# A layer with modulated norms, sparse attention and experts: another order of loads, splits and index heads in its opening

## The diff under test

The loads come in another order: two modulation weights fewer ahead of the last index-query chunk, image 1 behind it, the query chunks behind that, two output chunks ahead of the zero fill of a scratch tensor and two behind it. Chunks 5 to 12 are split by ScalarE and VectorE: 5 to 8 between index heads of image 0, 9 to 12 behind heads 1 to 4 of the first stage, which are unrolled. Of the modulation, only the first two vectors are computed at the start; the other four run on TensorE behind the small projections of image 1, and the gates are finished behind the first head of the first stage, 512 columns at a time. The index heads of image 0 are no longer done in pairs: the projection of head `h + 1` is cut into three pieces that stand between the logits of head `h`. The statistics of image 1 come behind index head 1, its transposes behind head 3.

```diff
-        wm_b = wq[:].rearrange("p a h s -> p (a h s)").bitcast(F32).rearrange("p (m k n) -> p m k n", m=4, k=KT)
-        grow = probs[:, 0:1024]
-        gtmp = rl[:].rearrange("p a s -> p (a s)")
-        gabs = pT[:].rearrange("p a s -> p (a s)").bitcast(F32)[:, 0:1024]
-
-        GROW = {2: 0, 5: 1}
+        gate = {2: xr[0:B, 0, :], 5: gaB[0:B, :]}
+        twos, gabs = xr[0:B, 1, :], xr[0:B, 2, :]
...
+        def place(c):
+            return c % 4 if c < 9 else (1, 3)[(c - 9) % 2]
         def raw(c):
             n = SMALL if c == 0 else 2048
-            return stage[:, c % 4, 0:n]
+            return stage[:, place(c), 0:n]
         def chunk_in(c):
-            n = 0
-            for d in range(c % 4, c + 1, 4):
-                n += 16 * (4 if d == 0 else 1)
-            return n
+            return sum(16 * (4 if d == 0 else 1) for d in range(c + 1) if place(d) == place(c))
...
-        def heads(eng, body, between=None):
+        def heads(eng, body, between=None, chunk=None):
             body(0)
             if between:
                 between()
-            with eng.Fori(1, H) as h:
+            if chunk:
+                for h in range(1, 5):
+                    body(h)
+                    chunk(h + 8)
+            with eng.Fori(5 if chunk else 1, H) as h:
...
-        def pairs(eng, body, between):
-
-            body(0)
-            between()
-            with eng.Fori(2, H - 1, 2) as h:
-                body(h)
-
+        def opening(eng, head, more):
+            for h in range(H):
+                head(h)
+                if h in more:
+                    more[h]()
...
-                    if c < 9:
-                        sp.wait_ge(s["w_lo"], c - 3)
-                    else:
-                        sp.wait_ge(s["w_lo2"], c - 8)
+                    sp.wait_ge(s["w_lo"], 1 + max(d for d in range(c) if place(d) == place(c)))
...
-                dst = wm_a[:, i] if i < 4 else wm_b[:, i - 4]
+                dst = wm_a[:, i % 4]
+                if i >= 4:
+                    sp.wait_ge(s["mod_mm"], 1)
                 sp.dma_start(dst, wmod_d[:, m * D:(m + 1) * D].rearrange("(k p) n -> p k n", p=P)).then_inc(wm_in[m], 16)
             load_x(0)
@@ -296,23 +298,32 @@
             load_mod(1)
             for c in range(4):
                 load_chunk(c)
-            for m in ORDER[2:]:
-                load_mod(m)
+            load_mod(3)
+            load_mod(4)
+            load_chunk(4)
             load_x(1)
-            for c in range(4, NCH):
+            load_mod(2)
+            load_mod(5)
+            for c in range(5, 9):
                 load_chunk(c)
-            sp.wait_ge(s["g_ok"], 1)
-            for i in range(2):
-                sp.dma_start(g_d[i], grow[0:B, i * D:(i + 1) * D]).then_inc(s["g_st"], 16)
+            load_x(2)
+            load_chunk(9)
+            load_chunk(10)
             sp.wait_ge(s["zero_ok"], 1)
             for r0 in range(0, ROWS_, 4 * P):
                 n = min(4, (ROWS_ - r0) // P)
                 sp.dma_start(xs_d[r0:r0 + n * P].rearrange("(p r) n -> p r n", r=n),
                              zrow[:, None, :].to_broadcast([P, n, 2 * D])).then_inc(s["zero_st"], 16)
+            load_chunk(11)
+            load_chunk(12)
+            sp.wait_ge(s["g_ok"], 2)
+            for i, m in enumerate((2, 5)):
+                sp.dma_start(g_d[i], gate[m]).then_inc(s["g_st"], 16)
             sp.wait_ge(s["g_st"], 32)
             for b in range(B):
-                load_x(b + 2 if b < B - 1 else B + 2)
+                if b:
+                    load_x(b + 2 if b < B - 1 else B + 2)
...
-            pool.wait_ge(s["mod_mm"], 4)
-            for i, c in enumerate(range(5, NCH)):
-                pool.wait_ge(st_in[c % 4], chunk_in(c))
-                pool.tensor_scalar(raw(c), raw(c), SW, 1.0, ALU.mult, ALU.mult).then_inc(s["pscale"], 1)
-                pool.wait_ge(s["pscale"], 2 * i + 3)
-                pool.tensor_scalar(split_dst(c, HI), raw(c), 1.0, 1.0, ALU.mult, ALU.mult).then_inc(s["pscale"], 1)
-                pool.wait_ge(s["pscale"], 2 * i + 4)
-                pool.tensor_tensor(split_dst(c, LO), raw(c), split_dst(c, HI), ALU.subtract).then_inc(s["w_lo2"], 1)
...
+                if c == 9:
+                    act.wait_ge(s["mod_mm"], 4)
+                act.wait_ge(st_in[place(c)], chunk_in(c))
...
             ln_sd(0)
-            split_hi(0)
+            for c in range(3):
+                split_hi(c)
             ln_affine(0)
-            for c in range(1, 5):
-                split_hi(c)
-            ln_sd(1)
+            split_hi(3)
+            split_hi(4)
             kv_hi(0)
...
+            def opening_q(h):
+                bank, dst = QB[h % 2]
+                act.wait_ge(s["qi_mm"], h + 1)
+                act.activation(dst[:, HI, :], bank[:], ACT.Copy, scale=SQ / (SX * SW)).then_inc(s["qi_hi"], 1)
+            def opening_head(h):
+                relu(h, 0)
+                relu(h, 1)
+                if h < H - 1:
+                    opening_q(h + 1)
+                relu(h, 2)
+                relu(h, 3)
             def second_input():
                 ln_affine(1)
-
-            pairs(act, first_pair, second_input)
+                act.wait_ge(s["ln_lo"], 2 * KT)
+            opening_q(0)
+            opening(act, opening_head, {1: lambda: ln_sd(1), 3: second_input,
+                                        **{2 * c - 5: (lambda c=c: split_hi(c)) for c in range(5, 9)}})
...
-                    heads(act, body, between)
+                    heads(act, body, between, split_hi if ph == 1 else None)
...
+            def take_gates():
+                for i, m in enumerate((2, 5)):
+                    dve.wait_ge(s["mod_mm"], i + 3)
+                    dve.tensor_copy(gate[m], MODB[m][0:B, :]).then_inc(s["g_cp"], 1)
             def gates():
-                for i, m in ((3, 2), (4, 5)):
-                    dve.wait_ge(s["mod_mm"], i)
-                    ins = dve.tensor_copy(grow[0:B, GROW[m] * D:(GROW[m] + 1) * D], MODB[m][0:B, :])
-                link(ins)
-                gr, gt, ga = grow[0:B, :], gtmp[0:B, :], gabs[0:B, :]
-                dve.tensor_scalar(gt, gr, 0.0, 2.0, ALU.is_ge, ALU.mult)
-                link(dve.scalar_tensor_tensor(out=ga, in0=gr, scalar=-1.0, in1=gr, op0=ALU.mult, op1=ALU.max))
-                link(dve.tensor_scalar_max(ga, ga, 0.25))
-                dve.scalar_tensor_tensor(out=gr, in0=gt, scalar=-1.0, in1=ga, op0=ALU.add, op1=ALU.mult).then_inc(s["g_ok"], 1)
+                dve.wait_ge(s["g_cp"], 2)
+                for m in (2, 5):
+                    dve.tensor_scalar(twos, gate[m], 0.0, 2.0, ALU.is_ge, ALU.mult)
+                    link(dve.scalar_tensor_tensor(out=gabs, in0=gate[m], scalar=-1.0, in1=gate[m], op0=ALU.mult, op1=ALU.max))
+                    link(dve.tensor_scalar_max(gabs, gabs, 0.25))
+                    dve.scalar_tensor_tensor(out=gate[m], in0=twos, scalar=-1.0, in1=gabs, op0=ALU.add,
+                                             op1=ALU.mult).then_inc(s["g_ok"], 1)
+                    dve.wait_ge(s["g_ok"], 1 if m == 2 else 2)
...
+            def opening_head(h):
+                acc(h, 0, 0, h == 0)
+                acc(h, 0, 1, h == 0)
+                if h < H - 1:
+                    opening_q(h + 1)
+                acc(h, 0, 2, h == 0)
+                acc(h, 0, 3, h == 0)
             ln_norm(0)
+            for c in range(3):
+                split_lo(c)
             modulation_columns(True)
             ln_lo(0)
-            split_lo(0)
-            for c in range(1, 5):
-                split_lo(c)
+            split_lo(3)
+            split_lo(4)
+            kv_lo(0)
+            opening_q(0)
+            opening(dve, opening_head, {1: lambda: ln_norm(1), 3: lambda: ln_lo(1),
+                                        **{2 * c - 5: (lambda c=c: split_lo(c)) for c in range(5, 9)}})
+            topk(0, lambda: kv_lo(1))
             modulation_columns(False)
-            gates()
-            ln_norm(1)
-            kv_lo(0)
-
-            def second_input():
-                ln_lo(1)
-
-            pairs(dve, first_pair, second_input)
-            topk(0, lambda: kv_lo(1))
+            take_gates()
...
+                    def between(ph=ph):
+                        ln_norm(ph + 1)
+                        if ph == 1:
+                            gates()
+                    heads(dve, body, between, split_lo if ph == 1 else None)
...
+            def opening_q(h, steps):
+                for k in steps:
+                    ins = three(QB[h % 2][0][:], [((lambda a: wqi[:, a, k, h * HD:(h + 1) * HD]), (lambda c: hT[:, 0, c, k, :]))],
+                                k == 0, k == KT - 1)
+                if KT - 1 in steps:
+                    ins.then_inc(s["qi_mm"], 1)
+            def opening_head(h):
+                q = QB[h % 2][1]
+                steps = [(0, 1), (2,), (3,)] if h < H - 1 else [()] * 3
```

(93 more changed lines are left out.)

## The program it belongs to

```python
mod = (silu(c) @ wmod).reshape(4, 6, 1, 512)          # c 4x512, wmod 512x3072
sa, ca, ga, sb, cb, gb = mod[:, 0], ..., mod[:, 5]
ga = (2 * (ga >= 0) - 1) * maximum(abs(ga), 0.25)     # gb the same
h = layernorm(x) * (1 + ca) + sa                      # x 4x512x512
x = x + ga * attention(h)
h = layernorm(x) * (1 + cb) + sb
x = x + gb * ffn(h)                                   # shared expert, and 4 of 16 experts per row

def attention(x):
    qi = hadamard((x @ wq_idx).reshape(B, S, 16, 128)); ki = hadamard(x @ wk_idx); iw = x @ w_iw
    logits = relu(einsum('bthd,bsd->bhts', qi, ki))
    I = where(causal, einsum('bth,bhts->bts', iw, logits), -1e30)
    idx = top_k(I, 64)                                # the 64 keys that each row keeps
    q, k, v = (x @ wq).reshape(B, S, 16, 128), x @ wk, x @ wv
    p = softmax(q . k[idx] * 128**-0.5)               # one k and v for all 16 heads
    return (p @ v[idx]).reshape(B, S, 2048) @ wo
```

## Where the time went without the edit

| what | value |
|---|---|
| time, median of 3 | 2066.28 us |
| span of the profiled execution | 2060.5 us |
| TensorE busy in the span | 1882.0 us (91%) |
| VectorE, ScalarE, GpSimd busy | 1410.2, 977.9, 525.9 us |
| TensorE busy in 60 to 80 us, 80 to 100, 100 to 120 | 5.44, 13.54, 5.25 us |
| granted TensorE clock there | 0.52, 0.83, 0.66 |
| GpSimd busy there | 19.58, 19.59, 15.25 us |
| TensorE busy in 200 to 250 us | 27.50 us |
| VectorE, one 128x512 normalisation (L571) at 8.61 us and at 67.57 us | 0.55 and 1.93 us |

### Profiler output for the unedited kernel

One profiled execution on the slowest core, in us unless ns is written; L12 is line 12 of the kernel. 1 busy time (PEld: TensorE's weight loads), 2 busy tenths in 40 slices (PEclk: granted clock), 3 DMA queues, 4 the chain that ended last, 5 costly groups with the idle time before them and its releaser, 6 DMA issues. The chain is left out here.

```text
span 2060.5 us, 41049 instructions
## 1 busy us (share of the span) xinstructions
PE 1882.0 (91%) x12896; PEld 1158.2 (56%) x12896; DVE 1410.2 (68%) x3016; ACT 977.9 (47%) x2015; POOL 525.9 (26%) x634
## 2 busy tenths in 40 slices
PE   8468699999999999998997799999999999999995
PEld 6223365545555455554554444488877878774442
DVE  4857776677767776777763644567777777777776
ACT  3143456506554256534652333356666665663331
POOL 1920112101111012101220372133333333334540
PEclk9789799999999999999998899999999999999998
DMA  9580000001000200001002384468887888856765
GB/s 342 210 325 0 0 0 0 0 8 60 0 0 0 67 0 0 0 21 46 0 0 72 134 306 158 178 242 290 284 292 273 286 282 286 289 211 234 262 197 174
DMA packets 92618, 284.77 MB, mean 138 GB/s; under 512 B 9608, under 2 KB 11144, under 8 KB 85392
## 3 DMA queue, kind: packets, MB, share of 16 engines
q1 hardware_dynamic: 68496, 143.51, 20.3%
q0 software_dynamic: 24064, 140.52, 19.2%
HBM read 216.87 MB, written 67.13 MB: 138 GB/s over the span
## 5 line engine op out<-in xcount | busy, mean ns | idle before, releaser
L1749 PE MATMUL fb<-tiles,wp 128*128 128x256 f16 (+3 forms) x3456 | 331.4, 255 | 11.8 <-DVE rhf L1552 10.8
L357 POOL TENSOR_SCALAR probs<-probs,erec 128x512 f32<-128x512 f32 (+3 forms) x256 | 132.0, 535 | 815.2 <-DVE erec L702 815.2
L1749 PEld LDWEIGHTS fb<-tiles,wp 128*128 128x128 f16 (+1 forms) x3456 | 298.6, 106 | 39.6 <-DVE rhf L1552 17.8
L1689 PE MATMUL fb<-wide,wp 128*128 128x512 f16 x1056 | 237.6, 382 | 4.8 <-DVE wp L1479 4.8
L1479 DVE SCALAR_TENSOR_TENSOR wp<-raw,wp 128x2816 f16<-128x2816 f32 (+1 forms) x92 | 203.1, 2208 | 50.6 <-ACT wp L1280 50.6
L779 PE MATMUL PJ<-hT,wide 128*128 128x512 f16 x768 | 177.2, 383 | 19.7 <-DVE iw L587 19.7
L466 ACT ACTIVATE probs<-probs,nmx 128x512 f32<-128x512 f32 (+3 forms) x256 | 140.5, 550 | 107.4 <-DVE nmx L712 107.4
L779 PE MATMUL PJ<-hT,wq 128*128 128x512 f16 x768 | 184.8, 381 | 1.8 <-ACT rl L391 1.8
L1689 PEld LDWEIGHTS fb<-wide,wp 128*128 128x128 f16 x1056 | 103.9, 99 | 131.5 <-DVE wp L1479 5.4
L1280 ACT ACTIVATE wp<-raw 128x2816 f16<-128x2816 f32 (+1 forms) x92 | 167.6, 1822 | 12.6 <-DMA raw<-in_w13s 12.6
L642 DVE SCALAR_TENSOR_TENSOR idx<-rl,iw,idx 128x128 f32<-128x128 f32 x240 | 134.3, 585 | 49.8 <-ACT rl L424 49.8
(11 more groups left out here) (241 smaller groups left out, 3074.4 us busy)
## 6 DMA issues: line engine op xcount, KB each, us to landing
raw<-in_w13s SPq DMA_DIRECT2D x44, 512.0 KB, 4.3
sorted_scratch<-zrow SPq DMA_DIRECT2D x20, 1024.0 KB, 13.2
tiles<-sorted_scratch SPq DMA_DIRECT2D x32, 512.0 KB, 4.5
expert_scratch<-yb SPq DMA_DIRECT2D x32, 512.0 KB, 4.3
raw<-in_w2s SPq DMA_DIRECT2D x44, 256.0 KB, 2.9
xt<-in_x SPq DMA_DIRECT2D x20, 256.0 KB, 4.3
wo<-in_wmod SPq DMA_DIRECT2D x4, 1024.0 KB, 10.6
oT<-in_wqi SPq DMA_DIRECT2D x4, 1024.0 KB, 7.8
```

What stands on the lines that cost most here:

```text
L357: pool.tensor_scalar(probs[:, span(t)], probs[:, span(t)], erec[:, t:t + 1], 1.0, ALU.mult, ALU.mult).then_inc(s["pn_ok"], 1)
L1689: ins = pe.matmul(bank[slot][:], wp13[:, wslot_, a, a0:a0 + P], hT[:, c, k, blk(b)], start=(i == 0), stop=(i == 11))
L1749: ins = pe.matmul(HB[ct][0:m, g, 0:w], wp13[:, u, a, a0:a0 + m], xT[:, u, c * KT + k, 0:w], start=(n == 0), stop=(n == 11))
```

## Timing with the edit

New time over old: 0.9758, so faster.

| | before | changed |
|---|---|---|
| time, median | 2066.32 us (2065.28 to 2070.68, 4 runs) | 2017.49 us (2013.71 to 2020.92, 4 runs) |
| ratio, 95% interval | | 0.9758 [0.9735, 0.9782] |
| span of the profiled execution | 2060.5 us | 2012.0 us |
| small projections of image 0 start | 46.5 us | 34.1 us |
| first logits of image 0 | 82.0 us | 48.6 us |

A forecast was written before the change was run, and what follows sets the result against it. TensorE was taken to be held by others until image 1's logits at 220.83 us, and to bound the stage after. Terms -36 - 12 + 3 + 12 = -33 gave 2033 us, 8 times in 10 between 2015 and 2049.

The forecast's parts named there:

- First logits at 46 us, minus 36: Opening of image 0: earlier last index-weight chunk (about 30 us) and faster VectorE start the first logits at 46 us, minus 36.
- Interleaved heads take 4.4 us each: Index heads of image 0: 5.34 us of projections and some 3.4 of logits a pair, so 4.4 us a head, 70 in all.
- Normalisation, transposes, affine and four splits stall TensorE 22 us; from first logits to top-k 92 us, minus 12: Index heads of image 0: image 1's preparation and four 4.2 us splits stall TensorE 22 us; stage 92 us for 104.
- Top-k plus 3, little slack: First top-k: later modulation (about 20 us) fills TensorE's 20.15 us wait; columns and gate copies on VectorE add 2: plus 3.
- Heads of image 1: 2 us for each split, 4 for the gates, plus 12: Stage of image 1, bounded by TensorE: four splits cost 2 us each and the gates' eight small operations 4: plus 12.
- The way to a slower kernel: Splits stall TensorE 4.2 us each, heads keep 5.12, first logits at 55, later stage loses 24: 2074 us; slower: 0.02.

## Afterwards

### Why the prediction was right, and where its terms were off

The kernel became 48.8 us faster, and the largest single cause, with about half of the gain, is the engine of the splits. In the kernel before, GpSimd splits eight weight chunks from 46.7 to 115.5 us, and in that time VectorE's operations on operands in SBUF (gates, normalisation, weighted sums, affine; not the statistics) wait for the end of the GpSimd instruction that is under way. Timeline of the kernel before, GpSimd (POOL) and VectorE (DVE), start and length first:

```profile
58.26 2.75 POOL L348 TENSOR_SCALAR wq<-oT 128x2048 f16<-128x2048 f32 x1
59.98 0.66 DVE L560 BATCH_NORM_STATS2 st<-xt 128x6 f32<-128x512 f32 x1
...
61.09 4.06 POOL L350 TENSOR_TENSOR wq<-oT,wq 128x2048 f16<-128x2048 f32 x1
62.53 2.90 DVE L571 TENSOR_SCALAR xt<-xt,mv,rs 128x512 f32<-128x512 f32 x1
65.11 2.07 POOL L346 TENSOR_SCALAR oT<-oT 128x2048 f32<-128x2048 f32 x1
65.54 1.93 DVE L571 TENSOR_SCALAR xt<-xt,mv,rs 128x512 f32<-128x512 f32 x1
67.27 1.95 POOL L348 TENSOR_SCALAR wq<-oT 128x2048 f16<-128x2048 f32 x1
67.57 1.93 DVE L571 TENSOR_SCALAR xt<-xt,mv,rs 128x512 f32<-128x512 f32 x1
69.30 4.10 POOL L350 TENSOR_TENSOR wq<-oT,wq 128x2048 f16<-128x2048 f32 x1
69.60 4.09 DVE L571 TENSOR_SCALAR xt<-xt,mv,rs 128x512 f32<-128x512 f32 x1
73.38 2.07 POOL L346 TENSOR_SCALAR oT<-oT 128x2048 f32<-128x2048 f32 x1
73.61 0.68 DVE L583 SCALAR_TENSOR_TENSOR vv<-PJ,vv 128x512 f16<-128x512 f32 x1
...
83.45 8.42 DVE L639 TENSOR_SCALAR idx<-rl,iw 128x128 f32<-128x128 f32 x4
91.80 10.73 DVE L642 SCALAR_TENSOR_TENSOR idx<-rl,iw,idx 128x128 f32<-128x128 f32 x4
104.62 4.67 DVE L577 TENSOR_TENSOR hT<-rl,hT 128x512 f16<-128x512 f32 x2 [2.09 <-ACT hT L398]
110.71 5.33 DVE L577 TENSOR_TENSOR hT<-rl,hT 128x512 f16<-128x512 f32 x2 [1.42 <-ACT hT L398]
```

Four like operations (L571, the normalisation of image 1) take 2.90, 1.93, 1.93 and 4.09 us; without GpSimd each takes 0.55. Read the ends: 62.53 + 2.90 = 65.43 with GpSimd's end at 65.15; 67.47 and 67.18; 69.50 and 69.22; 73.69 and 73.40. Each VectorE operation ends 0.28 or 0.29 us behind the GpSimd instruction that it met, whatever that one's length. It is not a slowing by a factor but a wait for an end, about one VectorE operation for each GpSimd instruction. With four chunks back on GpSimd in the changed kernel, the first of the four normalisations took 2.90 us and ended 0.29 us behind GpSimd's last instruction, and the three after it took 0.55 each.

The last four lines are the weighted sums of the first two heads and image 1's affine step, 29.15 us together. With the opening put back but for the engine of the splits and the order of the loads, the same work on VectorE takes 6.32 us:

```profile
69.64 0.54 DVE L656 TENSOR_SCALAR idx<-rl,iw 128x128 f32<-128x128 f32 x2
70.54 0.42 DVE L656 TENSOR_SCALAR idx<-rl,iw 128x384 f32<-128x384 f32 x1 [0.35 <-ACT rl L430]
71.20 0.49 DVE L656 TENSOR_SCALAR idx<-rl,iw 128x512 f32<-128x512 f32 x1 [0.24 <-ACT rl L430]
71.60 0.35 DVE L659 SCALAR_TENSOR_TENSOR idx<-rl,iw,idx 128x128 f32<-128x128 f32 x1
72.20 1.19 DVE L659 SCALAR_TENSOR_TENSOR idx<-rl,iw,idx 128x256 f32<-128x256 f32 x2 [0.25 <-ACT rl L430]
73.71 0.75 DVE L659 SCALAR_TENSOR_TENSOR idx<-rl,iw,idx 128x512 f32<-128x512 f32 x1 [0.32 <-ACT rl L430]
...
86.68 1.29 DVE L594 TENSOR_TENSOR hT<-rl,hT 128x512 f16<-128x512 f32 x2 [2.09 <-ACT hT L403]
89.46 1.29 DVE L594 TENSOR_TENSOR hT<-rl,hT 128x512 f16<-128x512 f32 x2 [1.49 <-ACT hT L403]
```

The normalisation takes 2.20 us there for 10.85, the gates 4.34 for 11.90. All four kinds of work together are 39.0 us shorter, and the stretch from the start of the small projections to the first top-k is 38.4 us shorter (101.2 for 139.6). Of these, 21.8 us lie behind the first logits (82.3 for 104.1).

The page "SBUF — State Buffer" of the Trainium skill says so in its section "SBUF: two separate sides": the port pair that the two share "is an exclusive lock, not a bandwidth split"; a VectorE instruction needs it in a mode with two ports or with two inputs in SBUF, and whichever engine comes second blocks for the whole of the other's instruction. By that rule, the trace agrees: the lengths above follow GpSimd's 1.95, 2.07 and 4.10 us.

That kernel, with the modulation, the gates, the normalisation's place and the pairs all put back, takes 2036.3 us, ratio 0.9865 where the whole change has 0.9758: 13.5 of the 24.2 thousandths gained, about half of the gain. The reverse, four of the eight chunks back on GpSimd, costs 12.2 us in the medians (2029.7 us), 16.1 us between the small projections and the top-k; all eight back with the rest left as changed was not run. The other causes, each undone alone: the four later modulation vectors ahead of the small projections again, 14.6 us (2032.1 us; 12.2 us at the top-k); the index heads by pairs again, 5.3 us (2022.7 us; 9.4 us between small projections and top-k); the last index chunk 3 MB later, 2.4 us (2019.9 us), which the intervals do not tell from none. With the rest as changed, undoing the place of the modulation costs about as much as giving GpSimd four of its eight chunks back. These numbers need not add up, since what one part leaves waiting another can fill.

Point by point:

- "First logits at 46 us, minus 36": 48.6 us, minus 33.4. The size held, its first reason did not: the prediction led with the loads, the last chunk at 30 instead of 40 us. With that chunk back behind 3 MB more, the first logits came at 50.5 us, 1.2 us later behind the start of the small projections, and these took 1.2 us longer themselves. The chain was modulation, affine, small projections and evictions. The prediction gave the four deferred modulation vectors no term in this step, and they are a large part of it: with them back in front, the small projections start at 47.5 for 34.1 us and the first logits at 60.8. The rest is VectorE, freed from GpSimd's splits and from the gates and the second normalisation.
- "Interleaved heads take 4.4 us each": 4.22 us. The sum of a projection and the logits was the right way to it.
- "Normalisation, transposes, affine and four splits stall TensorE 22 us; from first logits to top-k 92 us, minus 12": this is the step that missed. It took 77.6 us, minus 26.5. Of that 67.5 are sixteen heads at 4.22, so all the rest costs 10.1 us, not 22. The prediction did not divide its 22 us, but the four splits at 4.2 us in series, ScalarE's and VectorE's halves, are 16.8, so it must have taken most of that for lost. Two heads with a split between them take 9.17 us and two without 8.44: 0.73 us for each split, 2.9 for the four. TensorE has projections and logits to do meanwhile, and both engines catch up. The stall is 11.9 us and the heads 2.5 us of the 15.5 between the forecast 2033 and the measured 2017.5 us; the other three steps together make 1.3 us.
- "Top-k plus 3, little slack": plus 1.4. The deferred modulation takes 19.1 us there (134.50 to 153.6) and TensorE still waits 3.4 us at the end.
- "Heads of image 1: 2 us for each split, 4 for the gates, plus 12": 1.8 and 4.1 us, plus 9.7 for the stage.
- The way to a slower kernel (splits that stall TensorE in full, heads at 5.12 us, first logits at 55 us) did not occur in any part. With pairs a head does take 5.1 us, but there the splits are free.
- The prediction knew that VectorE needs 1.93 us for 0.55 under GpSimd, and used it for the first logits alone. The first pair of heads and image 1's affine lie in GpSimd's time as well: from 82.0 to 116.8 us there is one pair of logits, a second pair's projections and an affine. The prediction took the 104 us of this stage before without asking how much of it was GpSimd's: with the splits kept off GpSimd the stage took 82.3 us though heads went by pairs. So the largest cause of the gain in this stage has no term in the sum, and the measured time lies only 2.5 us above the lower end of the stated range.

### What to carry to other kernels

Before work is moved to GpSimd because it is idle, look at the line of VectorE operations beside it: where an SBUF-to-SBUF operation ends just behind each GpSimd instruction, the idle engine is paid with the busy one. Here the engine of eight chunk splits made about half of what the whole change gained. A split of 4.2 us, half on ScalarE and half on VectorE, costs TensorE a fraction if it stands where TensorE has other work (0.7 us between the interleaved heads, nothing between heads by pairs, 1.8 in the stage of image 1, where TensorE is busy all the time), so price such insertions by the slack of that stage and not by their length. A wait that a queue shows is a place, not an amount: with four chunks on GpSimd, moving image 1's normalisation ahead of the evictions put 8.0 us of waiting in front of the first projections, and the stretch up to the top-k grew by 0.6 us only (108.8 for 108.2).

### What the runs showed of the hardware that was not expected

- Not every VectorE operation waits for GpSimd. In the lines of the kernel before, the statistics (0.66 us) and evictions with PSUM as a source (0.68 us) keep their lengths with a GpSimd instruction under way; the normalisations, f32 `TENSOR_SCALAR` with one tensor source in SBUF, wait, and so do the weighted sums and the affine step with two. In the kernel with four chunks back on GpSimd an eviction from PSUM at 52.33 us takes 0.67 us just ahead of two weightings that take 5.74 together. The page "VectorE: DVE Perf Modes" of the Trainium skill, section "Why PSUM operands drop a tier", says that PSUM has one read port for this engine, so that a mode with both SBUF ports is out of reach there; the trace agrees as far as the lengths go, the modes themselves are not in it.
- The granted clock follows TensorE's waits. Before, in 60 to 80 us, with 5.44 us of work, it was 0.52, and 24 projections behind the long wait took 7.62 us; with the waits gone it is 1.00 and 24 projections in one piece take 5.34 us. Behind the shorter wait of 2.76 us, in the kernel with the opening put back but for the splits' engine and the loads, they took 7.03 us. The clock thus added about 2 us at that place, little beside the waits themselves. In the first 34 us the profile's clock and the lengths do not go together: from 18 to 22 us TensorE works through 20 products of the modulation in the changed kernel, at a granted clock of 1.00, and through 20 in the kernel with four chunks on GpSimd, at 0.50; from 14 to 18 us it is 21 at 1.00 and 35 at 0.97. There the lengths are to be trusted and not the clock.
- The runs of the changed kernel lie over 7.2 us (2013.71 to 2020.92), those of the kernel before in the same comparison over 5.4 us. The profiled ones differ already in when the small projections begin, 30.8 to 35.3 us in kernels alike up to there, and 3.1 of these 4.5 us are the pace of the 64 modulation products in front of them: 10.54 us with four chunks on GpSimd, 13.66 us in the changed kernel, with no wait for a load in either. What sets that pace was not tried.
